# Gates of the dense batch: one turn and a spread read through DRAM, in place of two turns in each dense step

**Profile.** The page is one execution under the profiler, slowest core; times in us unless marked ns, Lnnn a source line. Parts: engine busy times, 40 slices in busy tenths (PEclk is TensorE's granted clock), DMA queues, the critical chain, the costliest instruction groups (busy, mean ns, idle before and its releaser), DMA issues.

```text
span 631.2 us, 10985 instructions
## 1 busy us (share of the span) xinstructions
PE 546.6 (87%) x3630; PEld 397.4 (63%) x3630; DVE 425.6 (67%) x1361; ACT 257.9 (41%) x512; POOL 301.8 (48%) x360
## 2 busy tenths in 40 slices
PE   5767889999999898999998999879669799999693
PEld 2555867668658667857865865745425578887341
DVE  3998757658877967886877797644755765554244
ACT  2525125435526515543553551432344465554012
POOL 2409014025016724833762671673663466677483
PEclk9969989999999999999999999979879999999798
DMA  8999990000000200110020020010653655622793
GB/s 326 396 293 307 386 322 1 2 2 0 2 2 1 82 27 1 54 54 0 27 80 0 0 93 3 2 66 26 243 225 108 214 183 188 202 94 103 307 421 122
DMA packets 45142, 78.29 MB, mean 124 GB/s; under 512 B 3941, under 2 KB 35467, under 8 KB 44592
## 3 DMA queue, kind: packets, MB, share of 16 engines
q1 hardware_dynamic: 34848, 55.56, 25.8%
q0 software_dynamic: 7104, 16.98, 7.7%
q10 hardware_dynamic: 3152, 5.26, 2.3%
HBM read 37.09 MB, written 43.98 MB: 128 GB/s over the span
## 4 chain that ended last, share of the span: by engine, by line
PE 55%; DVE 19%; ACT 8%; issue 7%; POOL 6%; DMA 4%; DVEq 0%; ACTq 0%; POOLq 0%
PE ps L826 9%; PE ps L745 6%; ACT store_c L547 5%; PE ps L837 5%; PE ps L883 4%; PE ps L1054 4%; PE ps L895 3%; PE ps L799 3%; PE ps L1028 3%; PE ps L1012 3%; PE ps L853 2%; PE ps L777 2%; PE ps L1078 2%; PE ps L1042 1%; DMA out<-mix_lnE 1%
## 5 line engine op out<-in xcount | busy, mean ns | idle before, releaser
L1765 POOL DMA_INDIRECT xdisp<-send,slots x84 | 86.7, 1032 | 27.1 <-issue 27.1
L547 ACT ACTIVATE store_c<-ps 128x1024 f32<-128x1024 f32 x64 | 62.0, 1021 | 67.4 <-PE ps L883 67.4
L1776 POOL DMA_INDIRECT routed<-mix_gy,mix_where x64 | 62.8, 981 | 29.3 <-issue 24.2
L826 PE MATMUL ps<-x1hi,w13hi 128*128 128x256 f32 x256 | 61.0, 320 | 3.4 <-DVE hT L1300 2.2
L837 PE MATMUL ps<-w_sb,hT 128*128 128x256 f32 x256 | 60.4, 385 | 0.0
L745 PE MATMUL ps<-xT,win 128*128 128x256 f32 (+1 forms) x192 | 51.2, 413 | 5.0 <-DMA win<-in_w_in 3.4
L837 PEld LDWEIGHTS ps<-w_sb,hT 128*128 128x128 f32 x256 | 46.9, 190 | 13.0 <-issue 7.2
L1698 POOL TENSOR_TENSOR rstdA<-mvA,ln_eps 128x2 f32<-128x2 f32 x8 | 2.4, 306 | 107.1 <-DVE mvA L1211 107.1
L826 PE MATMUL ps<-x1lo,w13hi 128*128 128x256 f32 x256 | 52.4, 287 | 0.0
L826 PE MATMUL ps<-x1hi,w13lo 128*128 128x256 f32 x256 | 52.2, 286 | 0.0
L826 PEld LDWEIGHTS ps<-x1hi,w13hi 128*128 128x128 f32 x256 | 42.1, 195 | 13.5 <-issue 6.2
(11 more groups left out here) (262 smaller groups left out, 1213.9 us busy)
## 6 DMA issues: line engine op xcount, KB each, us to landing
routed<-send SPq DMA_DIRECT2D x1, 12288.0 KB, 78.9
xdisp<-send SPq DMA_DIRECT2D x1, 8832.0 KB, 47.1
mix_gx<-xdisp SPq DMA_DIRECT2D x16, 552.0 KB, 4.2
mix_wex<-in_wexp SPq DMA_DIRECT2D x1, 6144.0 KB, 20.6
mix_wex<-routed SPq DMA_DIRECT2D x4, 1536.0 KB, 21.7
xtok<-in_x SPq DMA_DIRECT2D x1, 2048.0 KB, 18.3
w13raw<-in_w SPq DMA_DIRECT2D x2, 1024.0 KB, 21.0
out<-mix_lnE ACTq DMA_DIRECT2D x8, 256.0 KB, 2.2
```

The source lines that it names most:

```text
L547: nc.scalar.activation(prob[n % 2][:, 2 * p:2 * p + 2, :], ps[:, 3 + 2 * p:5 + 2 * p, :], ACT.Exp)\
L826: last = mm(halves(bank[1 + h % 2])[:, q, :], w[:, q, c, h * P:(h + 1) * P], v[:, c, :], start=c + n == 0, stop=c == DT - 1 and n == 2)
L1765: Gp.indirect_dma_start(out=xdisp, out_offset=bass.IndirectOffsetOnAxis(ap=to[:, t, k:k + 1], axis=0), in_=row[:, t, :], in_offset=None, b ...
L1776: Gp.indirect_dma_start(out=routed, out_offset=bass.IndirectOffsetOnAxis(ap=where[:, j, i:i + 1], axis=0), in_=gy[:, j % YBUF, i, :], in_o ...
```

**Starting point.**

| | us |
|---|---|
| median of 3 executions | 636.78 |
| range | 633.88 to 637.36 |
| profiled execution, its time | 634.19 |
| profiled execution, its span | 631.2 |

**Computes.**

```python
scores = jax.nn.sigmoid(x_flat @ w_gate)
_, topk_idx = jax.lax.top_k(scores, TOPK)
w = jnp.take_along_axis(scores, topk_idx, axis=-1)
w = w / w.sum(-1, keepdims=True) * ROUTE_SCALE
...
up = jnp.einsum('ecd,edh->ech', x_disp, w_up)
g_r, v_r = jnp.split(up, 2, axis=-1)
h_r = jax.nn.silu(g_r) * v_r
out_r = jnp.einsum('ech,ehd->ecd', h_r, w_down)
y_ts = out_r[flat_e, pos_c]
routed = (y_ts.reshape(N, TOPK, C) * w[:, :, None]).sum(axis=1)
...
return (shared + routed).reshape(B, T, C)
x = _layernorm(x + _L1_ffn_ref(...))
```

**Modification.** The gates are turned once, after they are known: two transposes of 128 x 64 put all 64 experts by 256 tokens into PSUM, ScalarE copies them to `gates_T` and writes them to DRAM (64 KB). Four DMAs on ScalarE's queue, issued after ScalarE's step H.3, read them back into `wide_T`, each row repeated over 32 partitions, for all 16 dense steps (128 partitions x 16 KB). The dense step's widening and two transposes are gone, and VectorE multiplies by a slice of `wide_T` in SBUF. The first such multiply waits for the four DMAs. The first dense matmul also waits for ScalarE's copy, since the turn uses its PSUM bank. In the last stage, one semaphore's count is folded into another.

```diff
-        wide = d_sb("wide", [P, 2, LT, P])
+        gates_T = d_sb("gates_T", [E, L])
+        wide_T = d_sb("wide_T", [P, ET, L])
...
+        gate_rows = nc.dram_tensor("gate_rows", (E, L), F32, kind="Internal").ap()
...
-        EXPERTS = """R.ln1 K.2 X.first R.ln2 X.1 R.tr R.logit X.2 R.route R.pos X.3 R.gates H.3""".split() + \
+        EXPERTS = """R.ln1 K.2 X.first R.ln2 X.1 R.tr R.logit X.2 R.route R.pos X.3 R.gates H.3 R.spread""".split() + \
             [f"X.{n}" for n in range(LAG, GROUPS + LAG + 1)]
...
-            def q_widen(k):
-
-                if k == 0:
-                    at(act, "c_gates", 0, 1, 1)
-                if k >= 2:
-                    act.wait_ge(S["q_gt"], k - 1)
-                nc.scalar.activation(wide[:, k % 2, :, :].rearrange("p t (e h) -> p t e h", e=EPT),
-                                     kept[:, :, k * EPT:(k + 1) * EPT].unsqueeze(3).broadcast_to([P, LT, EPT, EH]),
-                                     ACT.Copy).then_inc(S["q_wide"], 1)
+            def q_turned(b):
+
+                act.wait_ge(S["q_gt"], 1)
+                nc.scalar.activation(gates_T[:, :], bank[5][0:E, 0:L], ACT.Copy).then_inc(S["q_wide"], 1)
+                act.wait_ge(S["q_wide"], 1)
+                act.dma_start(gate_rows, gates_T[:, :]).then_inc(s_gate, 16)
+
+            def q_spread():
+
+                act.wait_ge(s_gate, 16)
+                rows = gate_rows.rearrange("(k e) t -> e k t", e=EPT)
+                for i in range(EPT):
+                    act.dma_start(wide_T[i * EH:(i + 1) * EH, :, :], rows[i:i + 1, :, :].broadcast_to([EH, ET, L]))\
+                        .then_inc(s_gate, 16)
...
-                if LAG <= n < GROUPS + LAG - 1:
-                    q_widen(n - LAG + 1)
-
-            steps["R.gates"] = lambda _: q_widen(0)
+
+            steps["R.gates"] = q_turned
+            steps["R.spread"] = lambda _: q_spread()
...
                 if k == 0:
                     at(pe, "c_x3", DENSE, 2, 2)
                     at(pe, "c_sc", DENSE, 1, 1)
+                    pe.wait_ge(S["q_wide"], 1)
...
-            def q_gates(k):
-
-                pe.wait_ge(S["q_wide"], k + 1)
-                pe.wait_ge(S["g_h"], min(k + LAG, GROUPS))
-                if k:
-                    pe.wait_ge(S["q_h"], k)
-                for t in range(LT):
-                    last = tr(bank[0][:, D + t * P:D + (t + 1) * P], wide[:, k % 2, t, :], ident)
+            def q_gates(b):
+
+                at(pe, "c_gates", 0, 1, 1)
+                for t in range(LT):
+                    last = tr(bank[5][0:E, t * P:(t + 1) * P], kept[:, t, :], ident)
                 last.then_inc(S["q_gt"], 1)
...
-                if LAG <= n < GROUPS + LAG:
-                    q_gates(n - LAG)
...
+            steps["R.gates"] = q_gates
...
-                dve.wait_ge(S["q_gt"], k + 1)
+                if k == 0:
+                    dve.wait_ge(s_gate, 16 * (1 + EPT))
                 dve.wait_ge(S["q_v"], k + 1)
                 h = dh[:, k % 2, :]
-                V.tensor_tensor(h, h, bank[0][:, D:D + L], ALU.mult).then_inc(S["q_h"], 1)
+                V.tensor_tensor(h, h, wide_T[:, k, :], ALU.mult).then_inc(S["q_h"], 1)
...
-                    at(dve, "e_half", b, 1, 1)
+                    at(dve, "e_half", b, 2, 2)
...
-                    .then_inc(S["e_p"], 1)
-                at(pool, "e_p", b, 1, 1)
+                    .then_inc(S["e_half"], 1)
+                at(pool, "e_half", b, 1, 2)
```

More of the change, by code:

```diff
@@ L250, in mixed_kernel @@
         s_wexs = sem("s_wexs")
+        s_gate = sem("s_gate")
         s_gx = [sem(f"s_gx{n}") for n in range(XBUF)]
@@ L271, in mixed_kernel @@
                    k_mm k_add c_gates q_wide q_up q_gt q_th q_g q_v q_h q_dn
-                   e_pe e_half e_p e_shift e_acc e_var e_pow e_rstd e_ln""".split()
+                   e_pe e_half e_shift e_acc e_var e_pow e_rstd e_ln""".split()
         S = {n: sem(n) for n in names}
```

**Outcome.** Change in run time: +2.4%.

| | before | after |
|---|---|---|
| median, us | 637.07 (4 executions, 633.88 to 638.24) | 652.23 (4 executions, 649.47 to 653.96) |
| profiled execution: time, span | 634.19, 631.2 | 653.96, 652.1 |

The ratio after to before is 1.0244, with a 95% interval of 1.0196 to 1.0292: the change costs 15.2 us by the medians, with an interval of 12.5 to 18.6 us.

The account below looks back on a forecast made before the run. It took the experts' stage to be bound by the chain along TensorE, at the end through GpSimd's last scatter. Delay 8.2 less 2.5 regained gives 5.7 us late, taken as 5: 641.5 us, range 637 to 647.

Parts of the forecast that it names:

- The removed turns save 0.21 us in each of 13 steps on TensorE: Dense steps ahead of the last scatter: dropping their two turns takes at most 13 x 0.21 = 2.7 us off TensorE's path.
- TensorE idles about 1.5 us at the turn: At the shared matmul: the turn stands before it once gates are ready at 508.49; everything behind moves by about 1.5 us.
- the longer wait: At VectorE's first gate multiply: it waits some 8 us for the spread, and TensorE's wait at the turn is hidden in it.
- The first gate multiply waits: VectorE at 513.73 waits some 8 us with the eviction behind it; the scatter begun at 515.75 begins near 524.
- The reads are issued about 3.5 us after the gates: On ScalarE's queue: the spread is issued after ScalarE's copies of the moved shared matmul, put at about 512; gates ready 508.49.
- The reads land in 10 us: Spread of 2 MB in 1 KB rows: between 4.3 and 16 us, estimated 10, so it lands at 522.
- Of the delay 2.5 us come back: Twelve scatter groups from 515.75 to 579.53 took 63.8 us, need 61.3 at GpSimd's pace: at most 2.5 us regained.
- the sum was 8.2 - 2.5 = 5.7 us: Whole kernel: first scatter's delay of 8.2 us less 2.5 us regained leaves it 5.7 us late, of which 5 was taken.

**Why the prediction was right in direction and wrong in size.**

The main cause: the first gate multiply of the dense batch waits for the whole 2 MB of spread gates, and in VectorE's fixed order the eviction and the scatter of a group wait behind it. With a sixteenth of the bytes read and the turn, the write, the waits and the issues kept, the kernel took 638.72 us against 652.23, where the kernel before took 636.21 in the same comparison. So about 13 of the 15.2 us lost hang on the size of that read; 2.5 us, by the interval none to 5.5, are left for the turn, the write and the issues. In the trace a fall of TensorE's clock behind the wait is part of the 13.

Point by point, as the prediction put it:

- **The removed turns save 0.21 us in each of 13 steps on TensorE, 2.7 us at most: right.** With the turn, the write and the spread left out and 2 MB loaded ahead from an input, TensorE came to the end of the shared stretch 2.6 us sooner. Only 1.3 us of that reached the last scatter, since GpSimd issued the last scatters back to back, and the time was 634.45 us, not separable from the 636.21 of the kernel before.
- **TensorE idles about 1.5 us at the turn, and this is hidden in the longer wait: right.** It idled 1.28 us.
- **The first gate multiply waits, and the eviction and the scatter wait behind it: right.** It waited 10.9 us, and the first scatter behind it came 16.65 us late.
- **The reads are issued about 3.5 us after the gates: too early.** They went out 5.1 us after (516.55 - 511.41), since the 64 KB write to DRAM, which I had not priced, took 4.2 us and ScalarE waits for it. That is 1.6 us.
- **The reads land in 10 us: the step that failed.** From the first issue to the last landing it was 16.7 us (516.55 to 533.28), 6.7 more. I had scaled a group load by its bytes, between a lower bound of one load (4.3 us) and an upper bound of 3.8 loads (16 us; 2,048 KB over 552 KB is 3.7, which gives the 16), and took the middle; the measured time lies above the upper bound. The bytes alone did not set it, nor the loads beside them: the same 2 MB in 1 KB pieces from an input, each piece read once and by one DMA into all 128 partitions, landed in 10.5 us with three group loads issued in the same stretch, while the DMA engines moved 354 GB/s in all; during the spread they moved 167. The spread reads each row 32 times, into 32 partitions for each DMA; with each repeat as one stretch of 16 KB the longest landing was 11.0 us in place of 15.2. Whether the repeated source, the 32 partitions or the split into four DMAs cost the rest wasn't tried, and so the cause of that part stays open.
- **Of the delay 2.5 us come back: wrong, and the second step that failed.** From the first delayed scatter to the last, the kernel after took 1.5 us more than before (70.38 against 68.89). The prediction left TensorE's clock out: idle for 7.1 us in the wait, TensorE then worked at 0.52 of its clock, and five pieces of the chain took 9.42 us in place of 5.08. In the trace that cost 4.3 us, more than the removed turns gave. With the reads issued by SyncE and TensorE kept busy in the wait by matmuls that nobody reads, first to last scatter took 66.08 us, so 2.8 us came back there. The 2.5 itself came from a miscount: in the kernel before, 47 scatters lie between 515.75 and 579.53 and not the 48 of twelve groups, which end at 580.81 (65.06 us, for which GpSimd needs 61.3); so 3.8 us could come back at GpSimd's pace, and TensorE's 2.7 was the tighter bound.

So the sum was 8.2 - 2.5 = 5.7 us, of which 5 was taken; the two profiles show 16.65 + 1.5 = 18.1, and the medians 15.2. The strongest rival, that ScalarE's hold for the write and the four issues was to blame, fell: with the reads issued by SyncE ScalarE ran on, VectorE waited 13.1 us instead of 10.9, and the time was 650.06 us. With TensorE kept busy in that wait, the five pieces took 5.14 us in place of 8.41, and in the profiled execution the last scatter came 3.8 us sooner behind the gates (88.23 us against 92.03), yet the median time was 650.45 us; so the clock's share is shown in the trace only, and how much of it arrives in the time stays open.

**What to carry to other kernels.**

Replacing small work in every step by one large transfer moves the whole cost ahead of the first step: price the time from the data's birth to the last byte's landing (here 5.1 us to the issue and 16.7 us to land) against the work that can run meanwhile without it. If only a slice is needed first, what counts is when that slice lands (a read of one slice landed in 2.1 us here); a semaphore on all of it makes the first step wait for the last. A kernel that waits for each slice by itself wasn't tried. A stall that leaves TensorE idle should be charged twice on TensorE's path: for the wait, and for the slow matmuls that the trace shows behind it (here 9.42 us of work that takes 5.08 at full clock).

**What the runs showed of the hardware that I had not expected.**

- Four DMAs that read 64 KB of DRAM 32 times over, each into 32 partitions, were slower than one that read 2 MB once into 128: 15.2 us from the last of the four issues to its landing, against 10.5 us for the whole 2 MB from an input in pieces of the same 1 KB. The DMA engines moved 167 GB/s meanwhile, against 354.
- A write of 64 KB to DRAM took 4.2 us until it could be read, and 4.2 to 4.5 us in the five runs that kept it.
- A TensorE matmul of 128 x 256 in f32 by one 128 x 128 weight tile was carried out as two instructions, 20.9 us for 48 (96 in the trace).
